# A decoder layer with experts: gate-weighted expert rows added to x2 in memory by the scatter

### What is the reference?

```python
gout = xt @ Wg.T
topv, topi = jax.lax.top_k(gout, K)          # K = 2
w = jax.nn.softmax(topv, axis=-1)
comb = jnp.einsum('tke,tk->te', jax.nn.one_hot(topi, E, dtype=x.dtype), w)
g = jnp.einsum('th,efh->etf', xt, W1) + b1[:, None, :]
v = jnp.einsum('th,efh->etf', xt, W2) + b2[:, None, :]
h = jax.nn.silu(g) * v
eo = jnp.einsum('etf,ehf->eth', h, W3) + b3[:, None, :]
out = jnp.einsum('eth,te->th', eo, comb)
...
x = _layernorm(x + _L0_ffn_ref(x, ...), axis=-1)
```

### What was edited?

- The gates are computed right after the best two experts are known, stored to a table in memory (`gate_d`), and for each tile a second indirect transfer gathers the gate of each of its 128 slots.
- The hidden rows and the bias b3 are multiplied by the slot's gate, so that the rows that leave a tile are already weighted. Two multiplications and additions become `scalar_tensor_tensor`.
- Attention stores x2 twice, to `x2_d` (which the gathers read) and to `sum_d`. The scatter adds its rows to `sum_d` in memory (`compute_op=ALU.add`). Empty slots go to 128 spare rows.
- GpSimd's loop over the tiles is unrolled, and its indirect transfers take their indices from the tables, with no copy of the column.
- The last stage reads one row per token from `sum_d` and normalises it. Eight input and four output buffers are in turn, and VectorE's statistics run two groups ahead.

```diff
@@ constants
-DEPTH = 4
+DEPTH = 8
+STORES = 4
...
-    t[:, C_LANE + 1] = DUMP + 1 + np.arange(P)
+    t[:, C_LANE + 1] = DUMP + 1 + TOPK * np.arange(P)
@@ SyncE
                 sp.dma_start(x2_d[ds(i * SEQ, SEQ), :].rearrange("(a p) d -> p a d", p=P), x1_s).then_inc(s_x2out, 16)
+                sp.dma_start(sum_d[ds(i * SEQ, SEQ), :].rearrange("(a p) d -> p a d", p=P), x1_s).then_inc(s_x2out, 16)
...
+            sp.wait_ge(r_e, 2)
+            sp.dma_start(gate_d.rearrange("(p c) o -> p (c o)", p=P), gates[:, :, :].rearrange("p j t -> p (j t)")).then_inc(s_gate, 16)
...
-                a, n, h = i * GT * P, GT * P, i % DEPTH
-                sp.dma_start(yy[:, h], y_d[a * TOPK:(a + n) * TOPK, :]
-                             .rearrange("(a p j) d -> p a (j d)", p=P, j=TOPK)).then_inc(c_in[h], 16)
-                sp.dma_start(xx[:, h], x2_d[a:a + n, :].rearrange("(a p) d -> p a d", p=P)).then_inc(c_in[h], 16)
+                a, n = i * GT * P, GT * P
+                sp.dma_start(xx[:, i % DEPTH], sum_d[a:a + n, :].rearrange("(a p) d -> p a d", p=P)).then_inc(c_in[i % DEPTH], 16)
...
             for i in range(GROUPS):
+                sp.wait_ge(c_o, GT * (i + 1))
+                sp.dma_start(out[i * GT * P:(i + 1) * GT * P, :].rearrange("(a p) d -> p a d", p=P), oo[:, i % STORES])\
+                  .then_inc(s_out[i % STORES], 16)
                 if i + DEPTH < GROUPS:
-                    sp.wait_ge(c_pre, GT * (i + 1))
                     load_mix(i + DEPTH)
-                sp.wait_ge(c_o, GT * (i + 1))
-                sp.dma_start(out[i * GT * P:(i + 1) * GT * P, :].rearrange("(a p) d -> p a d", p=P), oo[:, i % 2]).then_inc(s_out[i % 2], 16)
@@ TensorE
-                pe.wait_ge(m_in[h], at(nth, 16, 16))
+                pe.wait_ge(m_in[h], at(nth, 32, 32))
@@ ScalarE
-            for i in range(GROUPS):
-                act.wait_ge(c_in[i % DEPTH], 32 * (i // DEPTH + 1))
-                if i >= DEPTH:
-                    act.wait_ge(c_o, GT * (i - DEPTH + 1))
-                for t in range(GT):
-                    A(zz[:, i % DEPTH, t, :], yy[:, i % DEPTH, t, 0:DIM], ACT.Copy,
-                      scale=gates[:, 0, i * GT + t:i * GT + t + 1]).then_inc(c_mix, 1)
@@ VectorE, routing (the gates' six operations move ahead of the lists)
+            ve.wait_ge(r_e, 1)
+            done(V.tensor_scalar(gate_a, gates[:, 1, :], 1.0, None, ALU.add))
+            done(V.reciprocal(gate_b, gate_a))
+            done(V.tensor_tensor(gate_a, gates[:, 1, :], gate_b, ALU.mult))
+            done(V.tensor_copy(gates[:, 0, :], gate_b))
+            V.tensor_copy(gates[:, 1, :], gate_a).then_inc(r_e, 1)
...
-            done(V.tensor_copy(scatter_l[:, :], empty))
+            done(V.tensor_copy(entry_i, empty))
+            V.tensor_scalar(scatter_l[:, :].bitcast(I32), entry_i, 1, None, ALU.logical_shift_right)
+            done(V.tensor_scalar(lane_g, entry_i, 254, 5, ALU.bitwise_and, ALU.logical_shift_left))
+            done(V.tensor_scalar(part_i, entry_i, 1, 5, ALU.bitwise_and, ALU.logical_shift_left))
+            done(V.tensor_tensor(lane_g, lane_g, part_i, ALU.bitwise_or))
+            done(V.tensor_scalar(part_i, entry_i, 8, None, ALU.logical_shift_right))
+            done(V.tensor_tensor(gate_l[:, :].bitcast(I32), lane_g, part_i, ALU.bitwise_or))
@@ VectorE, experts and last stage
-                V.tensor_tensor(h_s[:, h, :], silu_s[:, h, :], v_s[:, h, :], ALU.mult).then_inc(m_h, 1)
+                V.scalar_tensor_tensor(h_s[:, h, :], silu_s[:, h, :], slot_gate[:, ds(s, 1)], v_s[:, h, :], ALU.mult, ALU.mult).then_inc(m_h, 1)
...
-                V.tensor_tensor(yo[:, h, :], PS[:, 6, 0:DIM], b3_b[:, ds(e * DIM, DIM)], ALU.add).then_inc(m_yo, 1)
+                V.scalar_tensor_tensor(yo[:, h, :], b3_b[:, ds(e * DIM, DIM)], slot_gate[:, ds(s, 1)], PS[:, 6, 0:DIM], ALU.mult, ALU.add)\
+                 .then_inc(m_yo, 1)
...
-                for t in range(GT):
-                    V.scalar_tensor_tensor(zz[:, h, t, :], yy[:, h, t, DIM:2 * DIM], gates[:, 1, i * GT + t:i * GT + t + 1],
-                                           zz[:, h, t, :], ALU.mult, ALU.add).then_inc(c_pre, 1)
-                for t in range(GT):
-                    row_stats(t, zz[:, h], stats4[:, h], c_pre, i * GT + t + 1, c_st)
+                for t in range(GT):
+                    row_stats(t, xx[:, h], stats4[:, h], c_in[h], 16 * (i // DEPTH + 1), c_st)
@@ GpSimd
             def gather(s, nth, h):
-                G.tensor_copy(g_idx[:, h:h + 1], gather_l[:, ds(s, 1)]).then_inc(m_gi, 1)
-                wait_alone(po, m_gi, at(s, 1, 1))
                 G.indirect_dma_start(out=xg[:, h, :], out_offset=None, in_=x2_d,
-                                     in_offset=bass.IndirectOffsetOnAxis(ap=g_idx[:, h:h + 1], axis=0)).then_inc(m_in[h], 16)
+                                     in_offset=bass.IndirectOffsetOnAxis(ap=gather_l[:, s:s + 1], axis=0)).then_inc(m_in[h], 16)
+                G.indirect_dma_start(out=slot_gate[:, s:s + 1], out_offset=None, in_=gate_d,
+                                     in_offset=bass.IndirectOffsetOnAxis(ap=gate_l[:, s:s + 1], axis=0)).then_inc(m_in[h], 16)
...
+            def scatter(s, nth, h):
+                if s >= 1:
+                    po.wait_ge(m_out[1 - h], 16 * (nth + h))
+                po.wait_ge(m_yo, s + 1)
+                G.indirect_dma_start(out=sum_d, out_offset=bass.IndirectOffsetOnAxis(ap=scatter_l[:, s:s + 1], axis=0),
+                                     in_=yo[:, h, :], in_offset=None, compute_op=ALU.add).then_inc(m_out[h], 16)
...
-            def add_x2(i):
-                po.wait_ge(c_mix, GT * (i + 1))
-                G.tensor_tensor(zz[:, i % DEPTH], zz[:, i % DEPTH], xx[:, i % DEPTH], ALU.add).then_inc(c_sum, 1)
```

More of the change, by code:

```diff
@@ L175, in decoder_kernel @@
     x2_d = nc.dram_tensor("x2_rows", (TOK, DIM), F32, kind="Internal").ap()
-    y_d = nc.dram_tensor("expert_rows", (DUMP + P, DIM), F32, kind="Internal").ap()
+    sum_d = nc.dram_tensor("sum_rows", (TOK + P, DIM), F32, kind="Internal").ap()
+    gate_d = nc.dram_tensor("gate_rows", (P * TOPK * ROWTILES, 1), F32, kind="Internal").ap()
     with ExitStack() as ctx:
@@ L281, in decoder_kernel @@
         gather_l = sb("gather_l", [P, LIST_COLS], U32)
-        scatter_l = sb("scatter_l", [P, LIST_COLS], U32)
-        code_i = view(1, LIST_COLS, dt=I32)
+        scatter_l, gate_l = sb("scatter_l", [P, LIST_COLS], U32), sb("gate_l", [P, LIST_COLS], U32)
+        slot_gate = sb("slot_gate", [P, LIST_COLS])
+        code_i, entry_i, part_i, lane_g = (view(1, LIST_COLS, dt=I32) for _ in range(4))
+        gap, gate_a, gate_b = (view(1, ROWTILES) for _ in range(3))
         used[1] = mark
         xg = view(1, 2, DIM)
-        g_idx, s_idx = sb("g_idx", [P, 2], U32), sb("s_idx", [P, 2], U32)
         xgT = view(1, 2, DIM)
@@ L292, in decoder_kernel @@
         used[1] = 0
-        yy, xx = view(1, DEPTH, GT, TOPK * DIM), view(1, DEPTH, GT, DIM)
-        zz, oo = view(1, DEPTH, GT, DIM), view(1, 2, GT, DIM)
+        xx, oo = view(1, DEPTH, GT, DIM), view(1, STORES, GT, DIM)
         stats4, mv4, rstd4 = view(1, DEPTH, GT, 8), view(1, DEPTH, GT, 2), view(1, DEPTH, GT)
@@ L318, in decoder_kernel @@
         r_lane, r_tile, r_low, r_high = sem("lane_hot"), sem("tile_hot"), sem("code_low"), sem("code_high")
-        m_gi, m_si = sem("gather_idx"), sem("scatter_idx")
+        s_sum, s_gate = sem("sum_rows_set"), sem("gates_out")
         m_in, m_out = [sem(f"tokens_in{h}") for h in range(2)], [sem(f"rows_out{h}") for h in range(2)]
-        c_in, s_out = [sem(f"mix_in{h}") for h in range(DEPTH)], [sem(f"out_stored{h}") for h in range(2)]
+        c_in, s_out = [sem(f"mix_in{h}") for h in range(DEPTH)], [sem(f"out_stored{h}") for h in range(STORES)]
         m_xt, m_xs, m_g, m_v, m_ht, m_o = sem("xgT_mm"), sem("xgT_sb"), sem("g_mm"), sem("v_mm"), sem("hT_mm"), sem("o_mm")
         m_hl, m_gb, m_vb, m_si_, m_h, m_hs, m_yo = sem("hT_rest"), sem("g_bias"), sem("v_bias"), sem("silu"), sem("h_sb"), sem("hT_sb"), sem("yo_sb")
-        c_mix, c_sum, c_pre, c_st, c_mv, c_ve, c_rs, c_o = sem("mix_half"), sem("mix_plus_x2"), sem("mix_pre"), sem("mix_stats"), sem("mix_mv"), sem("mix_ve"), sem("mix_rstd"), sem("mix_out")
+        c_st, c_mv, c_ve, c_rs, c_o = sem("mix_stats"), sem("mix_mv"), sem("mix_ve"), sem("mix_rstd"), sem("mix_out")
         s_passed = sem("waits_passed")
@@ L384, in _ @@
             sp.dma_start(bO_b, bO.partition_broadcast(P)).then_inc(s_wo, 16)
+            sp.wait_ge(s_const, 16)
+            sp.dma_start(sum_d[TOK:TOK + P, :], cst[:, 0:DIM]).then_inc(s_sum, 16)
             def store_x2(i):
@@ L422, in _ @@
             wait_read(sp, PRODUCTS - 1)
-            sp.wait_ge(s_x2out, 16 * NB)
+            sp.wait_ge(s_x2out, 32 * NB)
             load_w2(W2_EARLY, NE)
@@ L444, in _ @@
             for i in range(GROUPS):
+                sp.wait_ge(c_o, GT * (i + 1))
```

(54 more changed lines are left out.)

### Where does the old version spend its time?

How to read it: one execution, slowest core, us unless ns; L and a number is a source line. 1 busy time by engine, 2 the same in 40 slices (tenths; PEclk the granted TensorE clock), 3 DMA queues, 4 the chain that set the end, 5 groups by cost and what they waited for, 6 DMA issues and landing times.

```text
span 1532.0 us, 28619 instructions
## 1 busy us (share of the span) xinstructions
PE 1307.2 (85%) x8158; PEld 858.1 (56%) x8159; DVE 1062.1 (69%) x3221; ACT 686.3 (45%) x1803; POOL 614.0 (40%) x1020
## 2 busy tenths in 40 slices
PE   4499899899899899899899898727999999999900
PEld 2266576576576576576576565524666666656600
DVE  5778768768768668768768767695666666666657
ACT  1266656656656656656656657311221222122121
POOL 2135425425425425425425424133444444444445
PEclk9599999999999999999999999857999999999955
DMA  4300000000000000000000000660111111111166
GB/s 155 93 1 15 28 15 15 29 15 15 29 15 15 29 15 15 29 15 15 29 15 15 1 15 2 221 260 28 45 48 45 48 45 48 45 45 47 45 227 219
DMA packets 48956, 78.45 MB, mean 51 GB/s; under 512 B 6736, under 2 KB 29776, under 8 KB 48464
## 3 DMA queue, kind: packets, MB, share of 16 engines
q1 hardware_dynamic: 41936, 58.24, 11.3%
q0 software_dynamic: 6912, 18.88, 3.9%
HBM read 59.41 MB, written 17.69 MB: 50 GB/s over the span
## 4 chain that ended last, share of the span: by engine, by line
PE 65%; DVE 16%; ACT 8%; issue 6%; DMA 3%; POOL 1%; SPq 1%; DVEq 0%; POOLq 0%; ACTq 0%
PE PS L694 16%; PE PS L627 10%; PE PS L717 7%; PE PS L611 7%; PE PS L538 5%; PE PS L601 4%; ACT arena L784 4%; DVE arena L989 3%; PE PS L473 2%; PE PS L528 2%; ACT w3L L760 2%; PE PS L708 2%; PE PS L499 2%; PE PS L465 2%; DMA arena<-x_rows 2%
## 5 line engine op out<-in xcount | busy, mean ns | idle before, releaser
L1369 POOL TENSOR_SCALAR arena<-arena 128x512 f32<-128x512 f32 (+3 forms) x512 | 277.2, 546 | 414.6 <-DVE arena L994 411.3
L784 ACT ACTIVATE arena<-arena 128x512 f32<-128x512 f32 (+3 forms) x512 | 285.4, 558 | 158.4 <-DVE arena L989 154.2
L694 PE MATMUL PS<-arena 128*128 x572 | 270.8, 596 | 0.7 <-DVE arena L1236 0.7
L989 DVE CUSTOM_DVE_ANT_0 arena<-PS,cst 128x512 f32<-128x512 f32 (+3 forms) x512 | 243.3, 476 | 9.9 <-PE PS L601 9.8
L611 PE MATMUL PS<-cst,arena 128*128 128x128 f32 x1280 | 224.7, 288 | 19.1 <-ACT arena L803 10.4
L601 PE MATMUL PS<-w3L 64*128 64x512 f32 (+3 forms) x1536 | 190.2, 353 | 12.5 <-DVE arena L989 12.1
L611 PEld LDWEIGHTS PS<-cst,arena 128*128 128x128 f32 x1280 | 142.2, 143 | 101.2 <-issue 47.2
L864 ACT ACTIVATE hTH<-PS 128x512 fp32r<-128x512 f32 x71 | 42.4, 597 | 323.4 <-PE PS L708 323.4
L627 PE MATMUL PS<-arena 128*64 128x512 f32 (+3 forms) x1024 | 154.9, 443 | 8.9 <-DVE w3L L904 8.2
L803 ACT ACTIVATE arena<-PS 128x512 f32<-128x512 f32 (+3 forms) x256 | 110.2, 431 | 112.7 <-PE PS L611 112.7
L601 PEld LDWEIGHTS PS<-w3L 64*128 64x128 f32 x1536 | 116.1, 188 | 77.3 <-DVE arena L989 48.9
(11 more groups left out here) (156 smaller groups left out, 2183.7 us busy)
## 6 DMA issues: line engine op xcount, KB each, us to landing
arena<-expert_rows SPq DMA_DIRECT2D x16, 512.0 KB, 4.3
arena<-in_xT SPq DMA_DIRECT2D x8, 512.0 KB, 3.9
arena<-in_cT SPq DMA_DIRECT2D x8, 512.0 KB, 5.0
arena<-in_x SPq DMA_DIRECT2D x8, 512.0 KB, 4.0
x_rows<-arena SPq DMA_DIRECT2D x8, 512.0 KB, 2.9
arena<-in_W3T SPq DMA_DIRECT2D x1, 4096.0 KB, 14.3
arena<-in_W1T SPq DMA_DIRECT2D x4, 1024.0 KB, 18.6
arena<-in_b SPq DMA_DIRECT2D x2, 2048.0 KB, 10.6
```

The lines of the kernel that those rows point to most:

```text
L694: last = mm(PS[:, bank + h, :], xgT[:, h, k * P:(k + 1) * P], w_e[:, k * FF:(k + 1) * FF], start=k == 0, stop=k == DC - 1)
L784: A(prob[:, b, 0:n], prob[:, b, 0:n], ACT.Exp, bias=smin[:, b:b + 1], scale=-1.0, accum_out=ssum[:, b:b + 1]).then_inc(a_e, 1)
L989: V.tensor_tensor_reduce(prob[:, b, 0:n], PS[:, score_bank(r, u), 0:n], cst[:, C_MASK + SEQ - n:C_MASK + SEQ], 1.0, 3.0 * FAR, ALU.add, AL ...
L1369: G.tensor_scalar(prob[:, b, 0:n], prob[:, b, 0:n], sinv[:, b:b + 1], 1.0, ALU.mult, ALU.mult).then_inc(g_n, 1)
```

### What were the times without the change?

| | us |
|---|---|
| median of three runs | 1536.2 (1531.11 to 1537.26) |
| the profiled execution, its own time | 1533.81 |
| its span in the profile | 1532.0 |
| PE / DVE / ACT / POOL busy | 1307.2 / 1062.1 / 686.3 / 614.0 |
| mean granted TensorE clock | 0.939 |

### What did the forecast say?

TensorE was taken to set the expert stage's period; the last stage, without matmul, was to shrink from 69 to 45 us. Sum: 1536.2 - 24 + 1.5 + 2.5 = 1516 us, range 1506 to 1535, with 0.8 for faster.

### What happened to the run time?

Run time went down by 1.8%.

The changed kernel takes 1505.9 us (median of four runs, 1504.1 to 1508.0) against 1534.8 us for the kernel before in the same comparison (1531.1 to 1537.3): a ratio of 0.9816, 95% interval 0.9802 to 0.9830. That is 29 us less. The forecast was 1516 us, 10 us too slow; the measured median, 1505.9, lies at the low end of its range, 1506.

What follows compares the result with a forecast made beforehand.

Steps and rivals of the forecast that it cites:

- The expert stage is bound by TensorE: Expert stage: TensorE, busy for all of a 100 us stretch at full clock, sets the period of 5.69 us per tile.
- an adding scatter costs nothing per tile: Expert stage: each must land before the next starts; up to about 4.5 us this costs only its own last landing.
- The case in which 71 chained scatters would have made the kernel 90 us slower: Expert stage: at 7 us each the scatters add 92 us, kernel about 1610 us; chance of slower 0.13.
- The added gate gathers: Expert stage: the gate gather adds 1 us of GpSimd issue per tile, which fits.
- 1.5 us for the last landing: End of the expert stage: the last adding scatter's landing adds, say, 1.5 us.
- 2.5 us ahead of the first tile: Before the first tile: a dozen short VectorE operations of about 0.2 us move onto the path, adding 2.5 us.
- The last stage was put at 45 us: Last stage, after the last scatter lands: 45 us in place of 69, so 24 us saved.
- 5 us until the first data: Start of the last stage: about 5 us until the first group is there.
- 34 us of VectorE's work: Last stage: the VectorE operations that remain take 16.7 + 11.9 + 5.5 = 34 us.
- 3 us of waits: Last stage: some 3 us of waits, counted beside VectorE's work.
- 3 us for the last store: End of the last stage: 3 us for the last store.
- the transfers (8.4 MB, 33 us): Last stage: 1 MB per group becomes 0.5 MB, so about 8.4 MB at 258 GB/s need 33 us.

### Why the prediction had the right direction and came out 10 us slow

**What made the kernel faster** is the last stage. From its first load to its last store it works for 30.1 us in place of 66.7, which is 36.6 us; 7 us of that are given back elsewhere. The main cause is that two limits of nearly equal height went away together:

| the last stage, first load to last store | us |
|---|---|
| before: 3 rows per token, mixing steps, four and two buffers | 66.7 |
| one row per token (the expert rows left out), nothing else changed | 54.9 |
| eight and four buffers, nothing else changed | 53.5 |
| one row and new buffers, mixing steps kept | 50.4 |
| new buffers and no mixing steps, three rows' bytes kept | 46.7 |
| one row and no mixing steps, old buffers kept | 33.9 |
| the change | 30.1 |

With three rows per token the transfers hold the work at 47 us and more (DMA 88% busy over the stage). With the mixing steps VectorE holds it at 50 us and more: in the two runs with one row and the steps kept it was busy for 47.7 and 43.2 us, began 5.2 us after the first load and then waited for about 1 us. Either removal alone stops at the other's limit. Taken away last, the steps are worth 20.3 us, the bytes 16.6 and the buffers 3.8; these need not add up to 36.6, since each is measured with the other two gone. The steps alone, with old buffers and three rows, were not tried.

**The expert stage is bound by TensorE and stays so: right.** The forecast said that an adding scatter costs nothing per tile as long as it lands within the tile's period of 5.69 us. The time from a scatter's issue to its landing rose from 2.4 to 3.8 us, and the period became 5.70. With a plain scatter put back in the changed kernel the time from the first gather to the last scatter was 417.6 us, against 417.2 with the add. The case in which 71 chained scatters would have made the kernel 90 us slower was never near: it needed 7 us each. The added gate gathers cost 0.95 us each of a GpSimd that went from 42% to 63% busy, and left the tile's period as it was.

**What comes on top was forecast as 1.5 us for the last landing, which held, and 2.5 us ahead of the first tile, which was twice too much.** The last landing cost 1.3 us. Routing grew by 1.2 us (40.4 to 41.7). The forecast counted a dozen short VectorE operations as new on the path; six came, of about 0.2 us each. The copy of an index column that used to stand before the first gather went away. The gates' operations moved earlier, but nothing was gained by that, as VectorE then waits 2.3 us for TensorE where they had stood. From the first gather to the last scatter it took 1.1 us more, which no term held, so that the total ahead of the last landing, 2.3 us, comes near the forecast by luck. Whether the change causes this 1.1 us is not shown: the four kernels with the old expert stage took 416.1, 416.3, 416.3 and 417.4 us for it, those with the new one 417.2 to 417.6.

**The last stage was put at 45 us; it took 36.1, and 32.8 without the wait at its end.** That is the term that was mis-sized. The forecast made it up of 5 us until the first data, 34 us of VectorE's work, 3 us of waits and 3 us for the last store. Measured, these are 2.7 us until the first data, 27.3 us from VectorE's first operation to the end of its last in place of 34 + 3, and 6.0 us from the last store on.

The 27.3 us hold 25.5 us of work and 1.8 us of waits. VectorE's work was forecast too long for two reasons. The normalising operation took 406 ns in place of 564, so its row is 11.5 us in place of 16.7: the rows before held the contention with GpSimd's adds, which the change removes with the adds. That is 5.2 us of the 8.6. The other 3.4 us are the sum itself: the three rows add up to 28.9 us in the kernel after, where the engine was busy for 25.5, as each operation's record overlaps the next by about 0.08 us.

The forecast also laid the saving to both the transfers (8.4 MB, 33 us) and the engines' steps, without saying which held the stage before. It read a DMA share of 79% for the stage, which holds for its first 40 us; over the whole stage it was 74%. And neither limit alone held the stage: with the mixing steps gone the same 16.8 MB were moved in about 47 us of work, and VectorE was busy for 46.8 us. A ring of four buffers on a chain from ScalarE over GpSimd to VectorE kept the two from overlapping, which cost the rest up to 66.7 us; with the deeper ring alone it was 53.5.

**What no term held: 3.4 us at the end.** The time from the last store's issue to the end grew from 2.6 to 6.0 us. By the raw records GpSimd's closing DRAIN lasted 7.4 us in place of 3.6 and ended 3.3 us after SyncE had seen all stores land. The four kernels with 144 indirect transfers (that before and three variants of it) show 3.6 us each; those with 217 show 7.3, 7.4 and 7.4 us, and one with 217 of which none adds shows 9.8. What sets the length is open: the number of indirect transfers and the unrolled loop both changed with it, and taking away only the add made it longer.

The sum in the spans: 0.1 us in attention, + 1.2 routing, + 1.1 tiles, + 1.3 landing, - 36.6 work of the last stage, + 3.4 end = - 29.5 us, and the spans, 1532.0 and 1502.6 us, differ by 29.4. The terms before the landing are small beside what differs without a cause in the code: with the same instructions ahead of it, the last stage began at 1462.7 to 1465.7 us in the four kernels with the old expert stage.

### What carries over to other kernels?

When a stage is at 70 to 80% on the transfers and an engine is busy for nearly as much of it (here 74% and 46.8 of 69.3 us), price both limits: removing one gives only the distance to the other, and a change that removes both is worth much more than either removal alone. Where a change takes an engine's neighbour away, don't carry the other engine's mean durations over: look for its shortest operations, where the neighbour was idle. Take an engine's work from its busy time in a window and not from a sum of rows, which counts overlaps twice. An accumulating scatter can replace reading rows back where each scatter's issue and landing, one after the other, fit well inside the period that something else sets.

### What did the runs show of the hardware?

An adding indirect scatter of 128 rows of 1 KB takes GpSimd 1.62 us to issue and lands 3.8 us after its start; a plain one takes 0.99 and 2.4 us. An indirect gather of 128 values of 4 bytes takes 0.95 us to issue and lands after 2.2 us, hardly less than the gather of 128 rows of 1 KB (0.99 and 2.8 us). The gather's row, and the median times from issue to landing, in the changed kernel:

```profile
L1403 POOL DMA_INDIRECT slot_gate<-gate_rows,gate_l x73: 944/952/974, 1047.1 to 1455.2; - x73
```

```profile
arena<-x_rows,gather_l POOLq DMA_INDIRECT x73, 2.8
slot_gate<-gate_rows,gate_l POOLq DMA_INDIRECT x73, 2.2
sum_rows<-arena,scatter_l POOLq DMA_INDIRECT x71, 3.8
```

The Trainium skill, DMA: Bandwidth & Descriptors, section "Anatomy of one DMA — SWDGE (gpsimd) path", gives a transfer that GpSimd issues a fixed cost of about 2.0 us beside its bytes. The 2.2 us for 512 bytes agree with it.

Two of VectorE's four operations in the last stage take longer when they start during GpSimd's add. In the kernel before, a pair of L1288 took 0.87 us while GpSimd did not add, and a single one 1.54 us where it began with an add (timeline; start, duration):

```profile
1482.89 0.87 DVE L1288 SCALAR_TENSOR_TENSOR arena<-arena,gates 128x256 f32<-128x256 f32 x2
1484.30 1.26 POOL L1451 TENSOR_TENSOR arena<-arena 128x512 f32<-128x512 f32 x1 [2.81 <-ACT arena L879]
...
1487.41 1.26 POOL L1451 TENSOR_TENSOR arena<-arena 128x512 f32<-128x512 f32 x1 [0.69 <-ACT arena L879]
1487.41 1.54 DVE L1288 SCALAR_TENSOR_TENSOR arena<-arena,gates 128x256 f32<-128x256 f32 x1
```

That is the add's own 1.26 us and the rest of the operation. The operation reads two inputs in SBUF. The Trainium skill, SBUF — State Buffer, section "Who interferes with whom", says that a VectorE instruction with two inputs in SBUF contends with a GpSimd instruction that reads SBUF; these rows agree.

The normalising operation, L1304, reads one such input and two scalars per partition, and it was held as well. Two of them took 1.75 us with an add (L1451) beginning at the second, where two took 0.73 us without one:

```profile
1493.57 1.75 DVE L1304 TENSOR_SCALAR arena<-arena 128x256 f32<-128x256 f32 x2
1493.91 1.26 POOL L1451 TENSOR_TENSOR arena<-arena 128x512 f32<-128x512 f32 x1 [1.09 <-ACT arena L879]
```

Of its 32 operations before, the six that started during an add took 0.79 to 1.42 us and the 26 others 0.40 to 0.42 us. The six took about 5.0 us longer than six of the others, nearly all of the 5.2 us by which this operation's row fell, from 16.7 to 11.5, when the adds were gone. The two statistics operations were not held: four of L889 started during an add and took 0.40 to 0.42 us, as the others did (0.40 to 0.42).

GpSimd's closing DRAIN can end a kernel: it lasted 3.6 us and was hidden in the kernel before (144 indirect transfers, a loop), and lasted 7.4 us in the open after the change (217, the loop unrolled). No view of busy times shows it; what betrays it is the distance between the last landing and the end of the span, 0.5 us before and 3.8 us after.
